# Turning one couple ahead, grouping heads in a softmax, and multiplies beside a scan in a graph network kernel

## The diff under test

The first logits are unrolled; TensorE turns couple w+1 before it multiplies couple w, and ScalarE evicts in that order. In both softmaxes each group of four per-head operations is issued with one wait at its end, some neighbours are issued without a wait between them, and the factor 1/4 behind the reciprocal becomes a factor 4 in the addition ahead of it. `GRU0` goes from 19 to 22. In each of the four steps TensorE issues six 128x512 multiplies into a PSUM bank that nobody reads then, before the carry's transposes.

```diff
-GRU0, DSTB = 19, -(-T * XF // 512)
+GRU0, DSTB = 22, -(-T * XF // 512)
...
+                turn(0)
+                for w in range(UNITS):
+                    if w + 1 < UNITS:
+                        turn(w + 1)
+                    product(w)
...
+                split(0)
+                turned(0)
+                for w in range(UNITS):
+                    b, slot, g, q0, nq = unit(w)
+                    if w % NC == 0 and b + 1 < EB:
+                        split(b + 1)
+                    if w + 1 < UNITS:
+                        turned(w + 1)
+                    act.wait_ge(s_hm, w + 1)
+                    a(ht_flat[slot][:, q0 * 256:(q0 + nq) * 256].rearrange("p (q h c) -> p h q c", q=nq, h=2),
...
+            def heads(op):
+
+                for h in range(HEADS):
+                    i = op(h)
+                chain(i)
...
-            for h in range(HEADS):
-                chain(v.tensor_tensor(sf[:, h, :], t1[:, h, :], last, ALU.mult))
+            heads(lambda h: v.tensor_tensor(sf[:, h, :], t1[:, h, :], last, ALU.mult))
             chain(v.tensor_tensor(t1, e, sf, ALU.add))
-            for h in range(HEADS):
-                chain(scan(mf[:, h, :], ns_f, t1[:, h, :], 0.0, ALU.mult, ALU.add))
+            heads(lambda h: scan(mf[:, h, :], ns_f, t1[:, h, :], 0.0, ALU.mult, ALU.add))
...
-            chain(v.tensor_single_scalar(tot, tot, 1e-16, ALU.add))
+            chain(v.tensor_scalar(tot, tot, 1e-16, float(HEADS), ALU.add, ALU.mult))
             chain(v.reciprocal(tot, tot))
-            chain(v.tensor_single_scalar(tot, tot, 1.0 / HEADS, ALU.mult))
...
+        def keep_warm(pe):
+
+
+            for _ in range(6):
+                nc.tensor.matmul(ps[:, 3, :], ident, hs[:, 0:512], start=True, stop=True)
+
...
                 if m < STEPS - 1:
                     src_old(pe, m, 0, (0, 1), (1, 0))
                     src_old(pe, m, 0, (0,), (2,))
+                keep_warm(pe)
                 carry_pe(pe, XF)
```

More of the change, by code:

```diff
@@ L929, in gat_logits0, with past @@
             NC = len(COUPLES)
-            def sp_(sp):
[L932 to L936, removed]
+            UNITS = NC * EB
+            def past(eng, done, n):
+                if n > 0:
+                    eng.wait_ge(done, n)
@@ L937, in body, with unit @@
+            def unit(w):
+                return w // NC, w // NC % 2, w % 2, *COUPLES[w % NC]
+            def sp_(sp):
+                for b in range(EB):
+                    sp.wait_ge(s_ht, NC * b + NC)
+                    sp.wait_ge(s_xt, NC * b + NC)
+                    sp.dma_start(h0d_dram[b], ht_flat[b % 2][:, 0:QB * 256]).then_inc(s_st, 16)
+                    sp.dma_start(xt_dram[b], xtb[b % 2]).then_inc(s_st, 16)
                     sp.wait_ge(s_st, 32 * b + 32)
                     sp.sem_inc(s_free, 1)
-                sp.sem_inc(s_free, 2)
@@ L941, in sp_ @@
-                loop(sp, EB, body)
             def pe_(pe):
                 mm, tr = nc.tensor.matmul, nc.tensor.transpose
[L946 to L970, removed]
@@ L972, in pe_, with turn @@
-                loop(pe, EB, body)
+                def turn(w):
+                    b, slot, g, q0, nq = unit(w)
+                    if w % NC == 0:
+                        pe.wait_ge(s_in, b + 1)
+                    past(pe, s_xt, w - 1)
+                    for q in range(nq):
+                        for d in range(2):
+                            t = tr(ps[:, g, (2 * q + d) * P:(2 * q + d + 1) * P],
+                                   stg[slot][:, d * SB + (q0 + q) * P:d * SB + (q0 + q + 1) * P], ident)
+                    t.then_inc(s_tr, 1)
@@ new lines, in product @@
+                def product(w):
+                    b, slot, g, q0, nq = unit(w)
+                    pe.wait_ge(s_xt, w + 1)
+                    past(pe, s_ht, w - 1)
+                    rhs = xtb[slot].rearrange("p (q d c) -> p q d c", q=QB, d=2)[:, q0:q0 + nq, 1, :]
+                    for h in range(2):
+                        m = mm(ps[:, 2 + 2 * g + h, 0:nq * P], wt[:, (W_H0A, W_H0B)[h]:(W_H0A, W_H0B)[h] + P],
+                               rhs, start=True, stop=True)
+                    m.then_inc(s_hm, 1)
+                    if w % NC == 0:
+                        past(pe, s_l12, b)
+                    for q in range(q0, q0 + nq):
+                        for d in range(2):
+                            m = mm(ps[:, 6 + slot, 48 * q:48 * q + 48],
+                                   xtb[slot][:, q * 256 + d * P:q * 256 + (d + 1) * P],
+                                   dv[:, D_XL[d]:D_XL[d] + 48], start=d == 0, stop=d == 1)
+                    if w % NC == NC - 1:
+                        m.then_inc(s_lg, 1)
@@ L974, in act_, with split @@
+                turn(0)
[3 more added lines that the diff above has]
+                    product(w)
             def act_(act):
                 a = nc.scalar.activation
-                def split(b, slot):
+                def split(b):
                     act.wait_ge(x_in, b + 1)
-                    a(stg[slot].rearrange("p (d t f) -> p t d f", d=2, f=XF),
-                      rows_x[:, bass.ds(b * BT, BT), 0:2 * XF].rearrange("p t (d f) -> p t d f", d=2),
+                    a(stg[b % 2].rearrange("p (d t f) -> p t d f", d=2, f=XF),
+                      rows_x[:, b * BT:(b + 1) * BT, 0:2 * XF].rearrange("p t (d f) -> p t d f", d=2),
@@ L981, in split @@
                       ACT.Identity).then_inc(s_in, 1)
[L983 to L1002, removed]
+                def turned(w):
+                    b, slot, g, q0, nq = unit(w)
+                    if w % NC == 0:
+                        past(act, s_free, b - 1)
+                    act.wait_ge(s_tr, w + 1)
+                    a(xtb[slot][:, q0 * 256:(q0 + nq) * 256], ps[:, g, 0:nq * 256], ACT.Identity).then_inc(s_xt, 1)
@@ new lines, in act_ @@
+                split(0)
+                turned(0)
+                for w in range(UNITS):
+                    b, slot, g, q0, nq = unit(w)
+                    if w % NC == 0 and b + 1 < EB:
[4 more added lines that the diff above has]
+                    a(ht_flat[slot][:, q0 * 256:(q0 + nq) * 256].rearrange("p (q h c) -> p h q c", q=nq, h=2),
+                      ps[:, 2 + 2 * g:4 + 2 * g, 0:nq * P].rearrange("p h (q c) -> p h q c", q=nq),
+                      ACT.Identity, bias=dcol(D_C0)).then_inc(s_ht, 1)
@@ L1004, in dve_ @@
             def dve_(dve):
-                def body(b, half, slot):
+                dve.sem_inc(s_l12, 1)
+                for b in range(EB):
                     dve.wait_ge(s_lg, b + 1)
                     nc.vector.tensor_tensor(
-                        l12v[:, :, bass.ds(b * BT, BT)], ps[:, 6 + slot, 0:12 * BT].rearrange("p (t j) -> p j t", j=12),
+                        l12v[:, :, b * BT:(b + 1) * BT], ps[:, 6 + b % 2, 0:12 * BT].rearrange("p (t j) -> p j t", j=12),
                         dv[:, D_LC:D_LC + 12].unsqueeze(2).broadcast_to([P, 12, BT]), ALU.add).then_inc(s_l12, 1)
-                dve.sem_inc(s_l12, 2)
@@ L1012, in dve_ @@
-                loop(dve, EB, body)
                 dve.wait_ge(x_in, EB)
@@ L1101, in softmax_dve @@
                 for part in (a_d, a_sd):
-                    for h in range(HEADS):
-                        chain(v.tensor_tensor(t0[:, h, :], part[:, h, :], last, ALU.mult))
-                    for h in range(HEADS):
-                        chain(scan(part[:, h, :], nl_f, t0[:, h, :], 0.0, ALU.mult, ALU.add, True))
+                    heads(lambda h: v.tensor_tensor(t0[:, h, :], part[:, h, :], last, ALU.mult))
+                    heads(lambda h: scan(part[:, h, :], nl_f, t0[:, h, :], 0.0, ALU.mult, ALU.add, True))
@@ L1106, in softmax_dve @@
                     carry_dve(dve, part[:, :, 0], HEADS, row_r, ALU.mult, ALU.add, 0.0, reverse=True)
[L1107 to L1110, removed]
+                    heads(lambda h: v.scalar_tensor_tensor(out=part[:, h, :], in0=sm, scalar=carry[:, h:h + 1],
+                                                           in1=part[:, h, :], op0=ALU.mult, op1=ALU.add))
@@ L1111, in softmax_dve @@
+            v.tensor_tensor(e, a_s, a_d, ALU.add)
+            chain(v.scalar_tensor_tensor(out=sf, in0=a_sd, scalar=0.2, in1=a_sd, op0=ALU.mult, op1=ALU.max))
             chain(v.scalar_tensor_tensor(out=e, in0=e, scalar=0.2, in1=e, op0=ALU.mult, op1=ALU.max))
-            chain(v.scalar_tensor_tensor(out=sf, in0=a_sd, scalar=0.2, in1=a_sd, op0=ALU.mult, op1=ALU.max))
             chain(v.tensor_tensor(t0, e, sf, ALU.max))
             for h in range(HEADS):
-                chain(scan(mf[:, h, :], ns_neg, t0[:, h, :], -BIG, ALU.add, ALU.max))
-                chain(scan(mr[:, h, :], nl_neg, t0[:, h, :], -BIG, ALU.add, ALU.max, True))
+                scan(mf[:, h, :], ns_neg, t0[:, h, :], -BIG, ALU.add, ALU.max)
@@ L1117, in softmax_dve @@
+            heads(lambda h: scan(mr[:, h, :], nl_neg, t0[:, h, :], -BIG, ALU.add, ALU.max, True))
```

(26 more changed lines are left out.)

## The computation

```python
def gat_conv(h, src, dst, W, a_src, a_dst, b):          # 2 layers, 4 heads, 64 features
    xh = (h @ W.T).reshape(N, H, C)
    e = leaky_relu(sum(xh * a_src)[src] + sum(xh * a_dst)[dst], 0.2)
    ex = exp(e - segment_max(e, dst)[dst])
    alpha = ex / (segment_sum(ex, dst)[dst] + 1e-16)
    return mean(segment_sum(xh[src] * alpha, dst), heads) + b
h = x @ node_W.T + node_b + drone
for layer in 2 layers:
    h = h + relu(layer_norm(gat_conv(h)))               # self loops are added to the edges
x = layernorm(x + h @ out_W.T + out_b)
for _ in range(4):                                      # GRU over bond messages
    msg = einsum('eij,ej->ei', edge_mats, h1[nbr])
    h1 = gru_cell(segment_sum(msg, dst), h1)
x = layernorm(x + h1)
```

## Baseline

| | |
|---|---|
| median of three runs | 4580.64 us (4579.07 to 4583.5) |
| the profiled execution's own time, its span | 4592.7 us, 4590.9 us |
| busy: PE, DVE, ACT, POOL | 75%, 71%, 41%, 71% |
| mean granted TensorE clock | 0.816 |
| first logits | 823 to 955 us, granted clock 0.50, PE busy 111.0 us, ACT 40.1 us |
| first softmax | 955 to 1004 us, DVE busy 37.0 us |
| first GRU blocks (19), matmuls of L1700 | about 1240 to 1547 us |
| second layer's first carries and softmax begin | 1709 us |
| second GRU blocks (43), matmuls of L1700 | about 2120 to 2828 us |
| messages of the first step begin on DVE | 2852.3 us |

### Profiler output for the unedited kernel

How to read it: one execution, slowest core, us unless ns; L and a number is a source line. 1 busy time by engine, 2 the same in 40 slices (tenths; PEclk the granted TensorE clock), 3 DMA queues, 4 the chain that set the end, 5 groups by cost and what they waited for, 6 DMA issues and landing times.

```text
span 4590.9 us, 41010 instructions
## 1 busy us (share of the span) xinstructions
PE 3448.0 (75%) x11680; PEld 1833.7 (40%) x11680; DVE 3262.1 (71%) x3949; ACT 1862.1 (41%) x2845; POOL 3281.4 (71%) x3166
## 2 busy tenths in 40 slices
PE   7999998745788654857888886878787787878640
PEld 4444444635334454733333333324333333433320
DVE  5897665058777318975778775996998799699740
ACT  3666665314666312445666664113222221322230
POOL 6777777775777778887777777756776775677376
PEclk9999999558999657979999998558777876877775
DMA  5333343211511320022111113004742771674000
GB/s 114 102 119 107 119 116 110 84 49 28 198 52 50 74 60 17 25 57 74 42 45 47 27 33 65 1 5 51 36 36 41 33 39 40 39 37 38 33 13 12
DMA packets 213703, 260.24 MB, mean 57 GB/s; under 512 B 89700, under 2 KB 145092, under 8 KB 212756
## 3 DMA queue, kind: packets, MB, share of 16 engines
q0 software_dynamic: 102592, 65.70, 17.9%
q1 hardware_dynamic: 110932, 192.43, 12.8%
HBM read 105.68 MB, written 132.94 MB: 52 GB/s over the span
## 4 chain that ended last, share of the span: by engine, by line
PE 26%; DVE 25%; issue 20%; POOL 18%; ACT 7%; DMA 2%; DVEq 1%; SPq 0%; ACTq 0%; POOLq 0%
POOL r L2675 9%; PE ps L623 8%; POOL h_tab L2657 5%; DVE r L1945 4%; POOL out L2657 4%; DVE r L1356 2%; DVE r L1849 2%; DVE r L1826 2%; ACT r L1779 2%; ACT r L1762 2%; PE ps L1919 1%; DVE r L1822 1%; DVE alpha L1937 1%; PE ps L1205 1%; DVE r L1255 1%
## 5 line engine op out<-in xcount | busy, mean ns | idle before, releaser
L2675 POOL DMA_INDIRECT r<-agg_tab,small x588 | 571.8, 972 | 322.6 <-issue 200.4
L2704 POOL DMA_INDIRECT r<-x_in,r x392 | 409.8, 1045 | 131.8 <-issue 119.1
L2649 POOL DMA_INDIRECT r<-x_tab,small x392 | 398.8, 1017 | 129.4 <-issue 128.0
L1700 PE MATMUL ps<-r,wt 128*128 128x512 f32 x496 | 284.4, 656 | 139.3 <-ACT r L1771 137.7
L1919 PE MATMUL ps<-l,stage 32*128 32x512 f32 x1176 | 324.0, 884 | 49.7 <-DVE alpha L1937 49.2
L2644 POOL DMA_INDIRECT pos_tab<-small x196 | 275.3, 1405 | 64.4 <-issue 61.8
L1822 DVE TENSOR_TENSOR r<-r 128x512 f32<-128x512 f32 x248 | 172.0, 694 | 189.3 <-ACT r L1762 188.4
L1779 ACT ACTIVATE r<-r,wt 128x512 f32<-128x512 f32 x248 | 179.0, 722 | 308.9 <-DVE r L1849 308.9
L2657 POOL DMA_INDIRECT h_tab<-r,small x196 | 209.6, 1069 | 117.2 <-issue 62.1
L1714 PE MATMUL ps<-r,wt 128*128 128x512 f32 x496 | 276.7, 642 | 21.3 <-DVE r L1832 21.3
L1937 DVE TENSOR_TENSOR alpha<-ps,r 128x1024 f32<-128x1024 f32 x196 | 238.1, 1215 | 75.9 <-PE ps L1919 55.0
(11 more groups left out here) (392 smaller groups left out, 8781.3 us busy)
## 6 DMA issues: line engine op xcount, KB each, us to landing
h_tab<-r SPq DMA_DIRECT2D x49, 512.0 KB, 3.9
r<-x_in SPq DMA_DIRECT2D x49, 256.0 KB, 3.0
x_tab<-stage SPq DMA_DIRECT2D x49, 256.0 KB, 4.0
x1d_tab<-stage SPq DMA_DIRECT2D x49, 256.0 KB, 4.3
r<-x1d_tab SPq DMA_DIRECT2D x49, 256.0 KB, 2.7
agg_tab<-stage SPq DMA_DIRECT2D x21, 448.0 KB, 2.4
r<-agg_tab,small POOLq DMA_INDIRECT x588
stage<-r SPq DMA_DIRECT2D x21, 448.0 KB, 4.8
```

Of the source, the lines that this page charges most:

```text
L1700: mm(ps[:, 2 * s, :], gate(W_HH, 1), gx[par][s] if m < n else gh[s], start=True, stop=True)\
L2649: nc.gpsimd.indirect_dma_start(rows(t), None, table, bass.IndirectOffsetOnAxis(ap=index(t), axis=0)).then_inc(done, 16)
L2675: nc.gpsimd.indirect_dma_start(rows(t), None, table, bass.IndirectOffsetOnAxis(ap=index(t), axis=0)).then_inc((got_even, got_odd)[t // BT ...
L2704: nc.gpsimd.indirect_dma_start(rows_x[:, t, d * XF:(d + 1) * XF], None, x, bass.IndirectOffsetOnAxis(ap=ends[:, t:t + 1], axis=0)).then_in ...
```

## A guess before measuring

GpSimd's unbroken queue between the first logits and the messages was taken to bound the kernel. An earlier queue (22 us) and the moved GRU trip (17 us) sum to 39 us, giving 4541 us, range 4512 to 4563.

## Measured

The edit saved 0.93% of the run time.

The changed kernel takes 4538.08 us (four runs, 4533.82 to 4541.47) against 4579.85 us of the kernel before beside them: ratio 0.9907, 95% interval 0.9890 to 0.9925, 41.8 us less. The profiled execution of the kernel before took 4592.7 us, 13 us above its median, so the two traces lie 58.9 us apart where the medians lie 41.8 us apart.

What follows compares the result with a forecast made beforehand.

Steps and rivals of the forecast that it cites:

- GpSimd's queue binds from the h1 scatter to the messages: First logits to messages: GpSimd's DMA issues run without a break from 1161 to 2822 us and bound the kernel there.
- The h1 rows come 19 + 4 = 23 us earlier: First logits: about 0.7 us of idle gone in each of 28 couples, 19 us; grouped softmax waits, about 4 us.
- up to 69 us at full clock: First logits: h1 rows come up to 69 us earlier if TensorE, no longer interrupted, is granted the full clock.
- the queue gains 22 us (26 at full clock): GpSimd's queue: 22 us taken for the sum; 26 us reckoned at full clock, as the payload gather must finish first.
- the likelier case: First logits: only the gaps close, so the h1 rows come some 23 us earlier; 22 us taken.
- first finish its payload gather: GpSimd at full clock in the logits: the payload gather, held up by moved VectorE scans, must finish first; 26 us then.
- Grouping the heads saves 4 us: Grouped softmax: drops waits around some 30 short operations, about 4 us.
- The moved trip of three GRU blocks gives 16 to 17 us, not its own 48: Start of messages: bond load is early, turns begin with the last gather; 16 to 17 us, though a trip takes about 48.
- the strongest way to the other side: Longer first GRU stage pushes second logits past GpSimd's queue by 48 us, multiplies cost 2 us a step; about 4592 us.
- The 160 us by which the prediction had that stage end ahead of the gather: First GRU stage: it ended 160 us before the gather that the second logits wait for.
- The multiplies beside the scans are worth nothing, and might cost 2 us a step at half clock: Message steps: multiplies priced at nothing, as the path is scan, row forming and store; half clock delays each carry 2 us.
- A slower kernel was priced at 4592 us: Whole kernel: a 48 us GRU trip plus 2 us a step give about 4592 us; slower by over 0.2%, chance 0.03.

## Afterwards

### Why the prediction held, and where its terms were off

**Main cause.** The kernel went from 4579.85 to 4538.08 us because GpSimd's unbroken queue of gathers and scatters, which ends in the gathers that the messages need, runs 28 us earlier, and because the messages then no longer wait for a GRU stage and a load behind it, 17 us. The first comes from the first logits, which end 81 us earlier, the second from the three GRU blocks that moved to the first GRU stage. In the two traces the last of those gathers is issued at 2793.0 instead of 2820.9 us and the messages begin at 2807.3 instead of 2852.3 us, 45 us where the medians differ by 41.8. With the old logits put back the kernel lost 20 us of its gain, with the three blocks put back 12 us, by their ratios; on one chip, against the kernel that only leaves out the extra multiplies, they cost 28 and 20 us. Replacing 28 of the 196 issues of its payload gather by one plain load, and nothing else, made the changed kernel 0.8% faster still (0.9827 of the kernel before, against 0.9907).

**GpSimd's queue binds from the h1 scatter to the messages: right.** With the logits put back in their old order the kernel lost 0.0044 of the time, 20 us, though that stage alone is 80 us longer. With the payload gather alone made shorter, the messages began 26.7 us earlier.

**The h1 rows come 19 + 4 = 23 us earlier, or up to 69 us at full clock, and the queue gains 22 us (26 at full clock): the likelier case was the wrong one, the sum near.** The step that failed is the clock, for which the gaps alone were priced. In the new order, with no gap left, TensorE went from 0.50 to 1.00, a couple from 5.21 to 2.14 us, and the rows came 88.4 us earlier, 19 more than the 69 that were the most allowed. The prediction had said that GpSimd must in this case first finish its payload gather, and that held: the gather, slowed by the moved scans (issues of 6.3 to 7.3 us), ended at 1146.7 us, 75 us after the rows were ready. The queue gained 11.8 us at the start of the h1 scatter, 21.9 at its end, since its mean issue fell from 1069 to 1018 ns, and 27.9 us at the last x1 gather. The term of 22 us was 6 too small. That 22 lay near was partly luck: it rests on a stage at half clock, and of the 27.9 us the scatter's shorter issues and 6 us more behind it are gains for which the prediction had no term.

**Grouping the heads saves 4 us: about right, and worth nothing.** The first softmax is 5.2 us shorter than the old one in the same kernel, but with both old softmaxes put back, waits and all, the kernel took 0.9909 of the kernel before, the same as with none. Those 5 us lie where the engines are ahead of GpSimd.

**The moved trip of three GRU blocks gives 16 to 17 us, not its own 48: right in the traces.** 45.0 - 27.9 = 17.1 us; on one chip the messages began 17.4 us later with 19 blocks again. Alone on the kernel before the same move gave 10.1 us, and the messages began 13.5 us earlier. The prediction had set aside, as the strongest way to the other side, that the longer first GRU stage pushes the second logits past GpSimd's queue; there that is at work, as GpSimd waits 8.4 us for x1 rows. It is 8 us and not a whole trip. The 160 us by which the prediction had that stage end ahead of the gather were not all free: the second logits themselves keep TensorE busy for 104 us, and three blocks take 49 (708 us for 43 blocks; the prediction wrote 48). In the changed kernel that wait is absent, since the first GRU stage starts earlier by what the logits gave back. So the moved blocks got their 17 us partly because the logits had made room, which the prediction did not say.

**The multiplies beside the scans are worth nothing, and might cost 2 us a step at half clock: nothing is right, the cost did not come.** The six take 0.89 us each at full clock and end 3.2 us before the scan does. Without them the kernel took 0.9890 (0.9873 to 0.9907) of the kernel before, and three steps took the same within 4 us on the same chip: no gain from them can be shown, and a small cost is not excluded.

**A slower kernel was priced at 4592 us: that does not follow from its terms.** They were a lost trip of 48 us and 2 us in each of four steps; on top of the forecast of 4541 us they make 4597, and 4614 without the 17 us of the moved blocks. Nothing in the forecast rests on it.

**What stays open.** The profiled executions before and after differ by 13.9 us more in the message steps. The medians lie 17 us closer together than these two executions, and the same three steps took 1179 to 1198 us over all traces, with and without the multiplies, and in the runs whose chip is known they went by the chip (1192 to 1198 us on one, 1181 to 1185 on another). So this is taken for the spread of executions and chips; what spreads them was not tried. Open is also what in the first logits brought the full clock, since their order and their unrolling came together, and the second logits, as free of gaps for 49 us, stayed at 0.50.

### What to carry to other kernels

Where a queue with an order of its own runs through several stages, price a shortened stage by how much earlier the queue's next issue can start, not by the stage: here 81 us of the stage were worth 28. Look at both sides of that issue, for what readies its data and for what still stands before it in the queue, and count what the earlier stages now slow there. When a gap of 0.7 us in 5 is closed on TensorE, allow for the clock and price both levels; a stage without gaps is not sure of the full one, as the second logits show.

### What the runs showed of the hardware

- TensorE in the first logits with gaps of 0.5 to 1.1 us was granted 0.50 throughout (with the old logits put back, 108.0 of 127 us busy); in the new order, with none, it was granted 1.00 from 822 us on, some 5 us after the start, on 128-column transposes and 48-column multiplies alike.
- No gap did not mean full clock: in the second logits of the same kernel TensorE had 48.86 of 49 us busy on 24-column multiplies and 128-column transposes and was granted 0.50; with 22 GRU blocks on the kernel before it was so for 102 us on end (101.55 busy).
- One issue of GpSimd stood still for each 6.6 us scan of VectorE over two SBUF tensors (7.26, 6.28, 6.28 and 6.27 us), while beside elementwise work over two SBUF tensors (974 to 987 us in the changed kernel) the issues took 0.97 and 1.97 us in turn.
- VectorE gained from issuing operations without a wait between: four scans of 196 columns took 1.94 instead of 2.37 us, four scalar-tensor-tensor operations 1.42 instead of 1.80. The Trainium skill, page VectorE: DVE Perf Modes, § The DRAIN you can't avoid, has eight copies taking the same 13.88 us with one wait or eight; here the short operations differ by about 0.1 us each, and the measurement decides.
